# A cross-attention and expert self-attention pair: prologue, gate and one copy reordered, one transfer split in four

### What is the reference?

```python
def _L0_xattn_ref(q, k, v, Wq, Wk, Wv):           # 16 heads of 8
    qp, kp, vp = relu(q @ Wq.T), relu(k @ Wk.T), relu(v @ Wv.T)
    A = softmax(8 ** -0.5 * einsum('bqhd,bkhd->bhqk', qh, kh))
    return einsum('bhqk,bkhd->bqhd', A, vh)

def _L0_ffn_ref(h, ...):                          # 8 experts of rank 16, 2 chosen for each sequence
    pooled = h.mean(axis=1)
    logits = relu(pooled @ gw1.T + gb1) @ gw2.T + gb2
    top_vals, top_idx = top_k(logits, 2)
    gates = softmax(top_vals)
    # q, k, v and the output: x @ Wm.T + sum_k gate_k * ((x @ V_k.T) * S_k) @ U_k.T + b
    q, k, v = svd_moe(h, 'q') * 8 ** -0.5, svd_moe(h, 'k'), svd_moe(h, 'v')
    return svd_moe(softmax(q @ k.T) @ v, 'o')

x = x + _L0_xattn_ref(_layernorm(x), ctx, ctx, Wq, Wk, Wv)
x = x + _L0_ffn_ref(_layernorm(x), ...)
```

### What was edited?

- Weights 3 to 14 are no longer turned one by one through two banks after the third chunk. They are turned into the four banks of the scores after the second chunk's queries, and five copies bring them to SBUF.
- The transfers of six small vectors move from the sync engine's queue to ScalarE's; the sync engine loads the context of chunk 2 and x of chunk 3 behind the weights.
- GpSimd writes the constant rows after the low parts of all three chunks; ScalarE's queue issues the maximum's rows of chunk 0.
- The maximum's rows of each chunk go by four transfers instead of one.
- The gate is spread over steps 11 and 12, and 18 and 19, and uses the second bank of the products (`av[1]`); the scores of its steps stay at their places.
- ScalarE copies the last products of a step ahead of the values in the first layer.

```diff
+    TURNED = ((3, 11), (4, 5, 6, 7), (8, 9, 10), (12, 13, 14))
+    COPIES = ((0, 3, 1), (0, 11, 1), (1, 4, 4), (2, 8, 3), (3, 12, 3))
+    W_DONE = 3 + len(COPIES) + 1
...
+        GATES_END = {12: 0, 19: 1}
...
+        def max_rows(c, e):
+            return qst[c.r][ROWS:ALL_ROWS, 4 * e:4 * e + 4].rearrange("r j p q -> r (j p) q")
+        def max_source(c, e):
+            return mxT[c.k][:, e // 2, S * (e % 2):S * (e % 2) + S]
...
-                sp.dma_start(gw1_nat[:], gw1).then_inc(d_vec, 16)
-                sp.dma_start(vb_bc[:], vb[None, :].broadcast_to([128, D])).then_inc(d_vec, 16)
-                sp.dma_start(ob_bc[:], ob[None, :].broadcast_to([128, D])).then_inc(d_vec, 16)
...
-                sp.dma_start(qst[c.r][ROWS:ALL_ROWS].rearrange("r (e j) p q -> r e (j p) q", e=4),
-                             mxT[c.k][:].rearrange("r g (e q) -> r (g e) q", e=2)).then_inc(d_shift[c.k], 16)
+                for e in range(4):
+                    sp.dma_start(max_rows(c, e), max_source(c, e)).then_inc(d_shift[c.k], 16)
...
             load(Chunk(0))
             for n in range(3):
                 weight(n, d_w3)
             load(Chunk(1))
-            load(Chunk(2))
+            load_x(Chunk(2))
             for n in range(3, NW):
                 weight(n, d_w)
+            load_ctx(Chunk(2))
+            load_x(Chunk(3))
             vectors()
-            load_x(Chunk(3))
             for j in range(3):
                 put(Chunk(j))
                 sp.wait_ge(c_kbd, j + 1)
...
                 if j == 1:
                     load_ctx(Chunk(3))
                     load_x(Chunk(4))
-            shift_in(Chunk(0))
...
                 pool.wait_ge(c_own, 1)
-                pool.wait_ge(ln_rs, 3)
-                pool.wait_ge(q_lo, lows)
+                pool.wait_ge(ln_rs, 4)
...
             ahead_rstd(Chunk(2))
-            shift_rows(0, 1)
             low_parts(Chunk(1))
-            shift_rows(1, 2)
             low_parts(Chunk(2))
             ahead_rstd(Chunk(3))
+            shift_rows(0)
+            shift_rows(1)
             ahead_rstd(Chunk(4))
...
+            def vectors():
+                nc.scalar.dma_start(gw1_nat[:], gw1).then_inc(d_vec, 16)
+                nc.scalar.dma_start(vb_bc[:], vb[None, :].broadcast_to([128, D])).then_inc(d_vec, 16)
+                nc.scalar.dma_start(ob_bc[:], ob[None, :].broadcast_to([128, D])).then_inc(d_vec, 16)
+                nc.scalar.dma_start(gb1_c[:], gb1[:, None]).then_inc(d_vec, 16)
+                nc.scalar.dma_start(gw2T[0:GH, :], gw2.rearrange("e g -> g e"), allow_slow_non_contiguous=True).then_inc(d_vec, 16)
+                nc.scalar.dma_start(gw2T[GH:GH + 1, :], gb2[None, :]).then_inc(d_vec, 16)
+            def weight_scale(n):
+                return SCALE if NAMES[n] in SCALED else 1.0
+            def first_weights():
+                for n in range(3):
                     act.wait_ge(w_ps, n + 1)
-                    nc.scalar.activation(wT[:, n, :], pa[n % 2][:, 0:128], ACT.Copy,
-                                         scale=SCALE if NAMES[n] in SCALED else 1.0).then_inc(w_done, 1)
+                    nc.scalar.activation(wT[:, n, :], pa[n % 2][:, 0:128], ACT.Copy, scale=weight_scale(n)).then_inc(w_done, 1)
+            def other_weights():
+                act.wait_ge(w_ps, 3 + len(TURNED))
+                for group, n, count in COPIES:
+                    col = 128 * TURNED[group].index(n)
+                    nc.scalar.activation(wT[:, n:n + count, :].rearrange("p n f -> p (n f)"),
+                                         (s1 + s2)[group][:, col:col + 128 * count], ACT.Copy, scale=weight_scale(n)).then_inc(w_done, 1)
+                act.wait_ge(w_ps, 4 + len(TURNED))
+                nc.scalar.activation(gw1T[:], s1[0][:, 256:256 + GH], ACT.Copy, scale=1.0 / S).then_inc(w_done, 1)
...
-                nc.scalar.activation(hid[0:GH, :], s1[0][0:GH, 0:B], ACT.Relu, bias=gb1_c[:]).then_inc(g_act, 1)
+                nc.scalar.activation(hid[0:GH, :], av[1][0:GH, 0:B], ACT.Relu, bias=gb1_c[:]).then_inc(g_act, 1)
...
-            weights(range(3))
+            vectors()
+            first_weights()
             ahead_apply(Chunk(0), range(NP))
             for j in range(3):
                 c = Chunk(j)
...
                     if j == 0:
                         act.wait_ge(c_vbd, 6)
                     values(c)
+                if j == 1:
+                    other_weights()
+            act.wait_ge(d_vec, 12 * 16)
+            nc.scalar.mul(qbs_c[:], qb_c[:], SCALE).then_inc(w_done, 1)
             act.wait_ge(c_ones, 2)
             for k in range(1, RING):
                 nc.scalar.dma_start(kbd[k][ROWS:ALL_ROWS].rearrange("r h t p -> r (h t p)"),
                                     kbd[0][ROWS:ALL_ROWS].rearrange("r h t p -> r (h t p)")).then_inc(d_ones, 16)
-            weights(range(3, NW))
-            act.wait_ge(w_ps, NW + 1)
-            nc.scalar.activation(gw1T[:], pa[NW % 2][:, 0:GH], ACT.Copy, scale=1.0 / S).then_inc(w_done, 1)
-            act.wait_ge(d_vec, 12 * 16)
-            nc.scalar.mul(qbs_c[:], qb_c[:], SCALE).then_inc(w_done, 1)
             maxT(Chunk(0))
+            act.wait_ge(mT_ok, 1)
+            for e in range(4):
+                nc.scalar.dma_start(max_rows(Chunk(0), e), max_source(Chunk(0), e)).then_inc(d_shift[0], 16)
...
             for s in STEPS:
                 a, p, d, t, v = s.att, s.prep, s.done, s.turned, s.val
                 exps(a, 0)
...
                 exps(a, 1)
                 if of(p, 0):
                     x_turned(p)
-                if s.gate is not None:
-                    gate_hidden(s.gate)
+                if s.gate_end is not None:
+                    gate_exp(s.gate_end)
                 if of(s.ahead, 0):
                     ahead_apply(s.ahead, range(0, 2))
                 if of(p, 0):
                     first_part(p, "k")
                 exps(a, 2, 3)
+                if s.gate is not None:
+                    gate_hidden(s.gate)
                 if p is not None:
                     first_part(p, "q")
                 if of(p, 1):
                     first_part(p, "k")
-                if s.gate is not None:
-                    gate_exp(s.gate)
                 products(a, 0)
                 exps(a, 4)
-                if t is not None and s.gate is None:
+                if t is not None:
                     maxT(t)
                 exps(a, 5)
                 if of(s.ahead, 0):
...
                 if of(d, 0):
                     result_apply(d)
                 exps(a, 6, 7)
-                if t is not None and s.gate is not None:
-                    maxT(t)
-                if of(v, 0):
-                    values(v)
                 if of(d, 0):
                     z_turned(d)
                 products(a, 1)
+                if of(v, 0):
+                    values(v)
             att_turned(LAST)
...
-                if j == 1:
-                    clear_stack(2)
-                    ahead_stats(Chunk(3))
+            ahead_stats(Chunk(3))
+            clear_stack(2)
             clear_av()
...
-                if s.gate is not None:
-                    gate_logits(s.gate)
-                if t is not None and s.gate is None:
+                if t is not None:
                     maxima(t, 6)
                     maxima(t, 7)
                 if of(p, 1):
                     gate_rank(p, "k", pa[0])
-                if t is not None and s.gate is None:
+                if t is not None:
                     max_parts(t)
+                if s.gate_end is not None:
+                    gate_weights(s.gate_end)
                 if p is not None:
                     rest(p, "kq"[p.layer])
                 if of(d, 0):
                     result_stats(d)
                 if p is not None:
                     rest(p, "qk"[p.layer])
-                if s.gate is not None:
-                    gate_weights(s.gate)
-                    gate_scales(s.gate)
-                    maxima(t, 6)
-                    maxima(t, 7)
-                    max_parts(t)
+                if s.gate_end is not None:
+                    gate_scales(s.gate_end)
                 if of(s.stat, 0):
                     ahead_stats(s.stat)
                 divide(a, 0)
...
                 if m is not None:
                     maxima(m, 2)
                     maxima(m, 3)
+                if s.gate is not None:
+                    gate_logits(s.gate)
...
+            def first_weights():
+                for n in range(3):
+                    if n == 2:
+                        pe.wait_ge(w_done, 1)
                     nc.tensor.transpose(pa[n % 2][:, 0:128], w_nat[:, n, :], ident[:]).then_inc(w_ps, 1)
+            def other_weights():
+                pe.wait_ge(d_w, 16 * (NW - 3))
+                for bank, names in zip(s1 + s2, TURNED):
+                    for j, n in enumerate(names):
```

(103 more changed lines are left out.)

### Where does the old version spend its time?

One profiled execution on the slowest core, in us unless ns is written; L12 is line 12 of the kernel. 1 busy time (PEld: TensorE's weight loads), 2 busy tenths in 40 slices (PEclk: granted clock), 3 DMA queues, 4 the chain that ended last, 5 costly groups with the idle time before them and its releaser, 6 DMA issues.

```text
span 702.1 us, 23499 instructions
## 1 busy us (share of the span) xinstructions
PE 617.4 (88%) x9754; PEld 443.6 (63%) x9754; DVE 471.2 (67%) x1254; ACT 329.9 (47%) x662; POOL 216.7 (31%) x324
## 2 busy tenths in 40 slices
PE   4453988888888887898999989999999999999996
PEld 2233666666666665665666756776667667776884
DVE  5632777777777756677777757766767676676752
ACT  5321667777776774645444332333323333233361
POOL 6810344444444443332222220222202221022010
PEclk9755999999999997999999999999999999999997
DMA  6798598989998784768688817866578555784311
GB/s 147 196 244 212 157 240 225 242 214 251 238 242 240 214 214 124 192 163 210 174 212 214 202 58 169 215 161 171 135 176 213 150 164 135 197 198 139 66 35 31
DMA packets 183971, 126.05 MB, mean 180 GB/s; under 512 B 11150, under 2 KB 171566, under 8 KB 183854
## 3 DMA queue, kind: packets, MB, share of 16 engines
q1 hardware_dynamic: 183842, 124.37, 68.4%
q10 hardware_dynamic: 24, 0.20, 0.2%
HBM read 64.05 MB, written 58.72 MB: 175 GB/s over the span
## 4 chain that ended last, share of the span: by engine, by line
PE 72%; ACT 7%; DMA 6%; issue 6%; SPq 5%; DVE 3%; POOL 0%; ACTq 0%; DVEq 0%; POOLq 0%
PE ps_s L1046 16%; PE ps_av L1080 10%; PE ps_s L1066 7%; PE ps_a L985 4%; PE ps_a L986 4%; PE ps_av L1089 3%; PE ps_a L1014 3%; PE ps_a L1029 2%; PE ps_a L975 2%; PE ps_a L1008 2%; PE ps_a L981 2%; PE ps_a L993 2%; PE ps_a L1015 2%; PE ps_a L1030 2%; DMA q_parts_dram<-qpart 2%
## 5 line engine op out<-in xcount | busy, mean ns | idle before, releaser
L601 ACT ACTIVATE prob<-ps_s 128x512 f32<-128x512 f32 x256 | 143.8, 597 | 128.3 <-PE ps_s L1066 128.2
L747 DVE TENSOR_REDUCE mx<-ps_s 128x8 f32<-128x512 f32 x256 | 164.8, 686 | 44.6 <-PE ps_s L1046 41.7
L1046 PE MATMUL ps_s<-kbd,qst 96*64 96x128 bf16 x2048 | 143.5, 293 | 15.5 <-ACT mxT L586 10.1
L1046 PEld LDWEIGHTS ps_s<-kbd,qst 96*64 96x64 bf16 x2048 | 104.4, 125 | 57.7 <-issue 36.6
L1066 PEld LDWEIGHTS ps_s<-qst,kbd 102*128 102x128 bf16 x2048 | 87.0, 118 | 43.6 <-issue 38.4
L1066 PE MATMUL ps_s<-qst,kbd 102*128 102x64 bf16 x2048 | 92.6, 200 | 10.0 <-DMA qst<-mxT 9.6
L435 POOL CAST qpart<-q_rest 128x512 bf16<-128x512 f32 x32 | 19.6, 611 | 230.9 <-DVE q_rest L725 230.9
L1080 PEld LDWEIGHTS ps_av<-prob,vbd 128*18 128x18 f32 x4096 | 60.2, 98 | 35.9 <-issue 19.7
L1080 PE MATMUL ps_av<-prob,vbd 128*18 128x64 f32 x4096 | 82.0, 221 | 0.1
L777 DVE TENSOR_TENSOR att<-ps_av,rden 64x128 f32<-64x128 f32 x256 | 73.9, 289 | 4.8
L608 ACT COPY av_sb<-ps_av 128x512 f32<-128x512 f32 x64 | 37.6, 588 | 62.0 <-PE ps_av L1080 61.9
(11 more groups left out here) (123 smaller groups left out, 952.9 us busy)
## 6 DMA issues: line engine op xcount, KB each, us to landing
kbd<-k_parts_dram SPq DMA_DIRECT2D x64, 384.0 KB, 6.4
qst<-q_parts_dram SPq DMA_DIRECT2D x32, 768.0 KB, 7.3
q_parts_dram<-qpart SPq DMA_DIRECT2D x32, 512.0 KB, 3.3
k_parts_dram<-kpart SPq DMA_DIRECT2D x32, 384.0 KB, 3.4
k_parts_dram<-kpart SPq DMA_DIRECT2D x32, 256.0 KB, 3.3
q_parts_dram<-qpart SPq DMA_DIRECT2D x32, 256.0 KB, 4.1
x<-in_x_dram SPq DMA_DIRECT2D x16, 256.0 KB, 6.0
ctx_sb<-in_ctx_dram SPq DMA_DIRECT2D x16, 256.0 KB, 5.9
```

The costliest lines, as they stand in the source:

```text
L601: nc.scalar.activation(prob[n % 4].rearrange("p h t -> p (h t)"), s2[n % 2][:], ACT.Exp).then_inc(exp_ok, 1)
L747: nc.vector.tensor_reduce(mx[:, 2 * g:2 * g + 2, :].rearrange("q b (g p) -> q g b p", p=NP)[:, :, :, p], s1[unit % 2][:].rearrange("q (g b ...
L1046: last = nc.tensor.matmul(s1[unit % 2][S * a:S * a + S, 128 * j:128 * j + 128], qst[c.r][0:ROWS, h, p, :], kbd[c.r][0:ROWS, h, :, p], star ...
```

### What were the times without the change?

| | before |
|---|---|
| median of three runs | 702.17 us (696.38 to 705.39) |
| the profiled execution's own time | 703.83 us |
| its span | 702.1 us |
| TensorE matmul busy | 617.4 us (88%) |
| VectorE busy | 471.2 us (67%) |
| ScalarE busy | 329.9 us (47%) |
| GpSimd busy | 216.7 us (31%) |
| share of the chain that ended last: PE / ACT / DMA / issue / SPq | 72 / 7 / 6 / 6 / 5% |
| mean granted clock of TensorE | 0.941 of full speed |
| moved by DMA | 126.05 MB, 180 GB/s |

### What was expected?

The prediction took TensorE as the first layer's limit, with DMA at 0.94 near its own. Prologue 9, copy order 10 and gate 11 summed to 30, so 702 - 30 = 672 us, 8 in 10 between 658 and 687.

### Faster or slower?

Run time went down by 3.4%.

The changed kernel took 676.19 us (median of four runs, 673.40 to 678.40), against 699.27 us for the kernel before beside it. The ratio is 0.9657 with a 95% interval from 0.9572 to 0.9742: faster by 3.4%, some 23 us.

A forecast was written before the change was run, and what follows sets the result against it.

The forecast's parts named there:

- Prologue, 9 us: Before step 0: fewer queued issues, freed GpSimd and rows issued by ScalarE save 9 us, not the whole wait.
- Copy order, 16 us of which 10 counted: First layer: values behind the last products save about 1.2 us in some fourteen steps, 16 us, of which 10 counted.
- the deduction: First layer: 10 of the 16 us counted, as a shorter step nears the limit of DMA, at 0.94.
- Gate, 11 us: Both gate runs hide when spread over two steps in another bank: 7 us first, about 4 second.
- the 4 us counted for it at the first gate: Stretch 270 to 290 us, after the wait for gexp: granted clock of 0.79 costs some 4 us more.
- Four transfers, "perhaps 1.5 us a step" and "it isn't what TensorE waits for": Issuing queue: four transfers for one cost perhaps 1.5 us a step, issues under half a microsecond; TensorE doesn't wait for it.
- The strongest way to the other side: DMA at 0.94 doesn't follow shorter steps, with added delays and clock dips: about 708 us; slower by over 2%: 0.03.
- extra small transfers that delay the stacks of queries: Part of the about 708 us case: the extra small transfers delay the stacks of queries; no size of its own.
- values copied late that hold up the next step's turning of x: Part of the about 708 us case: late values copies hold up the next turning of x; no own size.

### Why was the prediction right in its range and wrong in two terms?

**The main cause.** The kernel became 23 us faster because three parts (prologue, copy order, gate) gained 41.2 us and the fourth, the rows of the maximum in four transfers, took 17.4 us back. With the rows in one transfer and everything else as changed, the kernel took 658.82 us instead of 676.19, against 700.06 us for the kernel before beside it. TensorE's wait for the copied products (16.3 us from 70 to 270 us) and the gate's hold on the scores were real costs; what came in their place was a wait of 14.9 us for the stacks of queries that the first scores of the next chunks read, made by three more issues a step in the sync engine's queue.

**The forecast** was 672 us (658 to 687), as 9 us from the prologue, 10 from the copy order, 11 from the gate, and nothing from the four transfers. The sum was 30 us and the measured gain 23; the terms were these:

- *Prologue, 9 us.* It measured 9.0 us, but only where the rows go by one transfer (667.77 us with the old prologue against 658.82 with the new one). As it was shipped the first step's scores moved only from 67.03 to 63.40 us, since ScalarE's queue took 4.91 us to issue the four transfers of chunk 0 where one takes 0.78; with one transfer they began at 59.30.
- *Copy order, 16 us of which 10 counted.* With the values ahead again the kernel took 689.52 us, 13.3 us more, and the wait for the copied products came back at 16.3 us. The mechanism held, but the reason given for the deduction was wrong. The prediction took the DMA engines' busy share of 0.94 for a limit that shorter steps would meet. With the rows in one transfer the share was 0.98 from 80 to 240 us, at 259 GB/s against 233 before, and TensorE was busy 153.07 of 160 us. The undisturbed steps took 15.2 us, where those before took 16.75.
- *Gate, 11 us.* Put back alone, with the four transfers in place, it cost 9.1 us (685.32). Forecast were 7 us for the first gate and 4 for the second; by the marks in the trace (one copy of ScalarE in each step) they cost 4.7 and 4.5. Step 11 alone had suggested 8.6 us for the first, but with the gate put back the following steps caught up. A lower clock was part of the price, as forecast, but less than the 4 us counted for it at the first gate: in steps 11 to 13 the same matmuls were busy 51.36 us at a clock of 0.91 with the gate put back, and 49.86 us at 0.94 in the changed kernel.
- *Four transfers, "perhaps 1.5 us a step" and "it isn't what TensorE waits for".* This is the step that failed. The size was near, 2.1 us a step (4 x 0.737 - 0.814), though an issue took 0.74 us and not under half a microsecond. The conclusion was not: the queue issues in order (with five extra issues behind the rows' at 171.96 us, the store came at 176.65), the store of the queries stands right behind the rows, and the load of the stack behind that store, so the delay goes into the scores once the steps are shorter. Before the change there was slack: the waits for queries came to 0.9 us from 70 to 270 us. The prediction read the slack of the old kernel and used it for the new one. That it is the issues and not the packets was shown by two runs on top of the kernel with one transfer: five extra issues a step, which brought 160 tiny packets, took it from 658.82 to 684.35 us; one extra transfer of 288 pieces of 128 bytes, 304 packets, left it at 660.68.

So the forecast came within 4.2 us of the result by luck: a term that was left out (17.4 us) went against the amount by which the others together were set too low (41.2 us measured, 30 forecast). The parts do not simply add up either. The copy order and the gate brought 32.3 us together with the old prologue and one transfer, but cost only 13.3 and 9.1 us when each was put back beside the four transfers, while the wait for the queries fell from 14.9 us to 6.1 and 10.7: what the two parts won was partly waited away there.

The strongest way to the other side named extra small transfers that delay the stacks of queries: this did happen, at 17.4 us, where 41.2 would have undone the gain. It also named values copied late that hold up the next step's turning of x; from 70 to 270 us no wait of TensorE for that is listed.

The Trainium skill's page "DMA: Bandwidth & Descriptors", section "Issuing engines are not separate DMA queues", says that starting transfers on several engines saves only the sequencer's time to start them, usually small relative to the transfer. The time is small here too: 0.74 us in the median for an issue of the rows, where the stack of queries took 7.2 us in the median from issue to landing. It counts because one queue issues 15 transfers a step (12 with the rows in one) and those behind the rows are on the chain. The same page of the Trainium skill, section "Rules for kernel authors", advises one large transfer for many small ones, and this case agrees by 17.4 us, though not through the packets.

### What carries over to other kernels?

When a change shortens the steps, look again at every chain that had slack, and first at the queue that issues in order: walk from the store through the load to its reader, and add what stands ahead of it in the queue. Split a transfer only if its landing is waited for; whether the pieces would do less harm behind the transfers on the chain, or on an idle engine's queue, was not tried here. Where a change has several parts, its sum can hide one that costs; one run with each part put back shows it.

### What was not expected of the hardware?

- A DMA busy share near 1 did not tell what the engines could still move: from 80 to 240 us they moved 244 GB/s at 0.97, 259 GB/s at 0.98, and with 304 small packets a step more, 261 GB/s at 0.98, with the time unchanged.
- Queue time far below a step's length came back as time, by half to two thirds. Extra issues of 2.9 us a step (median) over some 13 steps of the first layer are 38 us of queue and cost 25.5 us; 2.1 us a step, 27 us of queue, and 4.1 us ahead of step 0 cost 17.4. One extra issue of 0.65 us a step cost 1.9 us, within the runs' spread: that much went into slack, as the store behind it had waited up to 0.7 us for GpSimd (6.0 us in ten steps).
- A transfer of 128 bytes from one row showed as 32 packets in the trace, 16 of 8 bytes and 16 of 4 bytes.
- Long waits came with a lower granted clock from 80 to 240 us, but not by their sum. It was 1.00 with 3.6 us of waits for queries (longest 1.5, from 70 to 270 us), 0.96 with 14.9 (longest 3.9), and 0.94 with 20.4 (longest 4.1). With the values copied ahead again, waits of 22.4 us of which none was over 2.0 ran at 0.98. How much of the 17.4 us is the clock and how much the waits themselves was not taken apart.
- What remains open is how the 17.4 us divide between the prologue and the steps, as no run split the transfers in one of them alone. By the marks, the kernel with one transfer was 4.4 us ahead of the changed one at step 0, 13.9 at step 10 and 17.2 from step 13 on.
